# Graph attention and a mixture of experts: the maximum of the weights over partitions through a store and a load

## What was changed

GpSimd no longer takes the maximum over partitions. The sync engine stores the three values of each partition to DRAM, waits for the store, and loads all 384 values back to every partition; it does so in the odd step, behind its load of x and its store of the attention's result, and ahead of its load of the adjacency. VectorE reduces the 384 values to three itself, and works out the scales later in its odd step, behind the statistics and the attention weights of that step.

```diff
+    wtop = nc.dram_tensor("wtop", [1, P * 3], F32).ap()
+        wtops = sb("wtops", [P, P, 3])
...
+            def spread_wmax(it):
+                sp.wait_ge(wmax_ready, it + 1)
+                sp.dma_start(wtop.rearrange("a (p m) -> (a p) m", p=P), wmax[:]).then_inc(wtop_stored, 16)
+                wait_apart(sp, wtop_stored, 16 * it + 16)
+                after(sp, wmaxa_ready, it)
+                sp.dma_start(wtops[:].rearrange("p q m -> p (q m)"), wtop.to_broadcast([P, P * 3])).then_inc(wtop_loaded, 16)
...
                 if Group(q, k - 2).exists(NG):
                     store_x1(Group(q, k - 2))
+                if k % 2 == 1 and here.exists(NG):
+                    spread_wmax(here.pair)
                 if Group(q, k + 1).exists(NG):
                     load_adj(Group(q, k + 1))
...
-            def max_over_partitions(e):
-                wait_apart(pool, wmax_ready, e + 1)
-                v.partition_all_reduce(wmaxa[:], wmax[:], P, RMAX).then_inc(wmaxa_ready, 1)
...
                     if last.exists(NG):
                         dispatch(last, 0, 2)
-                    if here.exists(NG):
-                        max_over_partitions(here.pair)
...
             def weights_max(it):
                 dve.wait_ge(w_loaded, 48 * (it + 1))
-                if not (isinstance(it, int) and it == 0):
-                    dve.wait_ge(wmaxa_ready, it)
+                after(dve, wtop_stored, 16 * it)
                 v.tensor_reduce(wmax[:], wst[:], AX_X, ALU.max, apply_absolute_value=True).then_inc(wmax_ready, 1)

             def weights_scale(it):
                 cw.begin(it)
+                dve.wait_ge(wtop_loaded, 16 * (it + 1))
+                v.tensor_reduce(wmaxa[:], wtops[:].rearrange("p q m -> p m q"), AX_X, ALU.max).then_inc(wmaxa_ready, 1)
                 dve.wait_ge(wmaxa_ready, it + 1)
...
                 if back.exists(NG):
                     residual(back, 0)
-                if odd and here.exists(NG):
-                    weights_scale(here.pair)
...
                 if here.exists(NG):
                     attention(here)
+                if odd and here.exists(NG):
+                    weights_scale(here.pair)
                 if front.exists(NG):
                     penalty(front)
```

More of the change, by code:

```diff
@@ L11 @@
 AX_X = mybir.AxisListType.X
-RMAX = bass.bass_isa.ReduceOp.max
 P = 128
@@ L321, in gat_moe_kernel @@
         wmaxa_ready = sem("wmaxa_ready")
+        wtop_stored = sem("wtop_stored")
+        wtop_loaded = sem("wtop_loaded")
         wscale_ready = sem("wscale_ready")
@@ L530, in dispatch @@
                                          oob_is_err=False).then_inc(scattered[2 * g.pair_slot + p], 16)
-            def max_over_partitions(e):
-                wait_apart(pool, wmax_ready, e + 1)
-                v.partition_all_reduce(wmaxa[:], wmax[:], P, RMAX).then_inc(wmaxa_ready, 1)
             pool.wait_ge(consts_ready, 4)
             def step(q, k):
-                front2, here, back = Group(q, k + 2), Group(q, k), Group(q, k - 1)
+                front2, back = Group(q, k + 2), Group(q, k - 1)
                 odd = k % 2 == 1
```

## The program it belongs to

```python
x = x + gnn(layernorm(x), adj, W, a)       # e = leaky_relu(Wh1 + Wh2^T); softmax where adj > 0.5; elu(att @ Wh)
x = x + ffn(layernorm(x), Wg, bg, W1, W3, W2)

def ffn(x):
    logits = xt @ Wg + bg
    top_vals, top_idx = jax.lax.top_k(logits, 2)
    gate_w = zeros((T, 8)).at[arange(T)[:, None], top_idx].add(softmax(top_vals))
    for w1, w3, w2, g in zip(W1, W3, W2, gate_w.T):   # W1, W3: 256 x 512, W2: 512 x 256
        y = y + g[:, None] * ((silu(xt @ w1) * (xt @ w3)) @ w2)
    return y
```

## The kernel as it stood

| | us |
|---|---|
| median of three runs | 979.08 (977.85 to 980.16) |
| the profiled execution, its own time | 975.99 |
| its span in the profile | 974.2 |
| TensorE busy | 834.9 (86%) |
| VectorE busy | 625.1 (64%) |
| ScalarE busy | 386.6 (40%) |
| GpSimd busy | 468.8 (48%) |

### Its profile

How to read it: one execution, slowest core, us unless ns; L and a number is a source line. 1 busy time by engine, 2 the same in 40 slices (tenths; PEclk the granted TensorE clock), 3 DMA queues, 4 the chain that set the end, 5 groups by cost and what they waited for, 6 DMA issues and landing times.

```text
span 974.2 us, 23623 instructions
## 1 busy us (share of the span) xinstructions
PE 834.9 (86%) x6634; PEld 722.4 (74%) x6635; DVE 625.1 (64%) x1802; ACT 386.6 (40%) x743; POOL 468.8 (48%) x475
## 2 busy tenths in 40 slices
PE   6769775776874609999999999999999999999993
PEld 5557564565653507999899989899899999899983
DVE  3788786696965665466665666666666656666662
ACT  2556544464543304333333333333333333333331
POOL 2011553655636576454545554544445445445544
PEclk9997877977867558999999999999999999999997
DMA  6043542554524355332332333333332333323210
GB/s 173 23 146 104 169 162 94 169 161 146 186 65 148 119 191 148 94 102 83 98 97 76 103 96 87 100 94 95 94 89 82 96 94 97 97 73 102 86 35 2
DMA packets 75420, 104.15 MB, mean 107 GB/s; under 512 B 18926, under 2 KB 57838, under 8 KB 75378
## 3 DMA queue, kind: packets, MB, share of 16 engines
q1 hardware_dynamic: 55026, 51.97, 19.3%
q0 software_dynamic: 19776, 50.63, 15.2%
q10 hardware_dynamic: 576, 1.07, 0.3%
HBM read 60.86 MB, written 46.44 MB: 110 GB/s over the span
## 4 chain that ended last, share of the span: by engine, by line
PE 63%; issue 11%; DVE 11%; POOL 5%; DMA 5%; ACT 2%; SPq 1%; DVEq 0%; POOLq 0%; ACTq 0%
PE bank L1348 12%; PE bank L1349 12%; PE bank L1350 12%; PE bank L1375 6%; PE bank L1376 6%; PE bank L1377 6%; PE bank L1336 3%; POOL disp L528 3%; DMA wst<-in_L_ffn_W_dram 3%; PE bank L1254 2%; DVE wmax L971 2%; DVE wall L990 2%; POOL rs L514 1%; DVE uu L872 1%; DVE st L819 1%
## 5 line engine op out<-in xcount | busy, mean ns | idle before, releaser
L1348 PE MATMUL bank<-rows,wall 128*128 128x256 f16 x1136 | 310.2, 273 | 0.0
L1349 PE MATMUL bank<-rows,wall 128*128 128x256 f16 x1136 | 310.1, 273 | 0.0
L1350 PE MATMUL bank<-rows,wall 128*128 128x256 f16 x1136 | 310.1, 273 | 0.0
L585 POOL DMA_INDIRECT out_dram<-xs,yidx x142 | 144.1, 1015 | 224.5 <-DVE xs L1144 203.2
L578 POOL DMA_INDIRECT xs<-out_dram,yidx x142 | 148.1, 1043 | 71.0 <-issue 41.1
L717 ACT ACTIVATE exh<-xs 128x512 f16<-128x512 f32 x142 | 89.4, 630 | 211.6 <-DVE xs L1129 211.6
L528 POOL DMA_INDIRECT disp<-rows,idx x128 | 134.4, 1050 | 51.2 <-issue 47.8
L1375 PE MATMUL bank<-wall,exh 128*128 x568 | 154.9, 273 | 0.0
L1376 PE MATMUL bank<-wall,exh 128*128 x568 | 154.9, 273 | 0.0
L1377 PE MATMUL bank<-wall,uu 128*128 x568 | 154.8, 273 | 0.0
L1129 DVE SCALAR_TENSOR_TENSOR xs<-bank,tsc,xs 128x512 f32<-128x512 f32 x142 | 106.4, 749 | 44.2 <-ACT xs L711 25.2
(11 more groups left out here) (179 smaller groups left out, 1153.7 us busy)
## 6 DMA issues: line engine op xcount, KB each, us to landing
wst<-in_L_ffn_W_dram SPq DMA_DIRECT2D x24, 512.0 KB
x1s<-disp SPq DMA_DIRECT2D x36, 260.0 KB
whs<-disp SPq DMA_DIRECT2D x35, 260.0 KB, 2.9
xs<-in_x_dram SPq DMA_DIRECT2D x16, 512.0 KB, 5.2
out_dram<-x1s SPq DMA_DIRECT2D x16, 512.0 KB, 4.7
xs<-out_dram,yidx POOLq DMA_INDIRECT x142, 2.8
out_dram<-xs,yidx POOLq DMA_INDIRECT x142
adjs<-in_adj_dram SPq DMA_DIRECT2D x16, 128.0 KB, 6.2
```

The lines of the kernel that those rows point to most:

```text
L585: v.indirect_dma_start(out_rows, bass.IndirectOffsetOnAxis(ap=yidx[t % 4][:, j:j + 1], axis=0), yr[t % 2][:, j, :], None, bounds_check=T - ...
L1348: v.matmul(dst, hi, xhi[s][:, k, :], start=(k == 0), stop=False)
L1349: v.matmul(dst, hi, xlo[s][:, k, :], start=False, stop=False)
L1350: last = v.matmul(dst, lo, xhi[s][:, k, :], start=False, stop=(k == KD - 1))
```

## Expected

Up to about 360 us VectorE and GpSimd were taken to bound the kernel in turn, then TensorE. Savings of 30 us in six pairs and 12 us in the tail sum to 42 us, giving 937 us, range 921 to 954.

## On the chip

Faster: a run takes 3.6% less time than it did.

The changed kernel takes 943.21 us (median, 942.27 to 944.08) where the kernel before takes 979.37 in the same comparison: a ratio of 0.9637, with a 95% interval from 0.9617 to 0.9657, or about 36 us less. The profiled executions have spans of 974.2 and 940.4 us.

A forecast was written before the change was run, and what follows sets the result against it.

The forecast's parts named there:

- The direction: Whole kernel: faster by over 0.2%, chance 0.94; within 0.2%, 0.02; slower by over 0.2%, 0.04.
- the two gaps: GpSimd idles 5.90 us ahead of its maximum and about 7 us ahead of its next power operation; the change removes both.
- the places of the gain: 30 us in the six pairs that precede the last stretch, and 12 us in that stretch on GpSimd.
- the 30 us of the loop: Six pairs ahead of the last stretch: 5 us saved in each, from VectorE's 7.04 us wait for GpSimd shrinking.
- The gain in a pair: In a pair VectorE's wait falls from 7.04 to some 1.5 us, and its added reduction costs about 0.55: 5 us saved.
- The load of the maxima: Sync engine's new round trip: store and load at 2.9 us each, about 1 us of issue, rows arriving near 230.2 us.
- new reduction: VectorE's reduction of 384 elements: about 0.55 us, estimated from 0.40 us for one of 256 in the trace.
- The work moved into the wait: VectorE's statistics and attention weights, now first, take 1.7 us while the rows arrive; some 1.5 us of waiting remain.
- The tail: Last stretch, where the chain runs through GpSimd: gaps of 7.05 and 6.75 us, of which 12 us are counted as gain.
- The way to a slower kernel: Sync engine's order: store, load and adj at 6.2 us each delay adj's penalty in eight pairs, giving about 1016 us.

## Looking back

### Why the forecast of 937 us came near, and where its terms were off

The forecast was 937 us, with a range from 921 to 954; 943.2 us were measured. The direction, the two gaps and the places of the gain were right. One step of the argument was not, and several sizes were off.

**The main cause.** Before the change GpSimd was the full engine of the loop from the third pair of groups on. Its maximum over partitions takes 0.38 us, but GpSimd stands still for about 6 us ahead of it and for about 7 us ahead of the next power operation. Its timeline in the kernel before:

```profile
233.64 0.38 POOL L534 PARTITION_ALL_REDUCE wmaxa<-wmax  x1 [5.90 <-issue]
...
249.53 1.68 POOL L514 TENSOR_TENSOR rs<-ve,half 128x8 f32<-128x8 f32 x1 [7.30 <-issue]
...
273.91 0.38 POOL L534 PARTITION_ALL_REDUCE wmaxa<-wmax  x1 [6.11 <-issue]
```

With the gaps, 16 scatters and two power operations, a pair takes it about 40 us (39.6 to 41.8 from one maximum to the next), and from 100 us on it waits for no other engine longer than 0.3 us. The change takes the operation off GpSimd, and both gaps go with it. Two runs show that this is the cause: with the operation run again on GpSimd, its result read by nobody, and the new store and load kept, the kernel took 980.2 us, a ratio to the kernel before of 1.0008 (0.9987 to 1.0028); with the operation replaced by an addition of the same tile, and no store or load at all, it took 921.0 us, and both gaps were gone. The Trainium skill, in "GPSIMD Engine Reference", section "Instruction dispatch", says that the first call to freshly loaded code on this engine pays about 6 us with no instruction visible in the profile. The idle 5.8 to 6.1 us ahead of the operation in the last six pairs before the change agree with that figure; that they are such a load is not shown by a run.

**The step that failed: which gain is whose.** The forecast took the 30 us of the loop from the length of VectorE's wait for GpSimd, and counted GpSimd's own gaps only in the tail. But with GpSimd's operation run again beside the new path, VectorE's wait for the maxima fell from 46.1 to 8.5 us and the time did not move, for VectorE and ScalarE then waited for GpSimd's power operation instead (13.6 and 33.7 us between 60 and 320 us; none and 6.9 us before the change). The wait was the sign of a full engine, not the cost itself. That the sum still came near is partly luck: the wait happened to measure how far VectorE's own work fell short of GpSimd's 40 us. The pair of 39.96 us without the wait of 7.04 us is 32.9 us, and with the addition on GpSimd, where VectorE has no such wait, the same pair takes 32.3 us.

**The gain in a pair: 5 us forecast, 4.5 measured in a full pair and 4.0 in the mean of seven.** The interval from one reduction of the weights to the next fell from 39.96 to 35.46 us in the sixth pair, and from 38.1 to 34.2 us in the mean; the early pairs, in which GpSimd was not yet full, gained less (the second 0.6 us). The load of the maxima was taken as 2.9 us and lands after 4.6 us; the store was taken as 2.9 us too, and lands after 2.3 us in the median (2.44 us in the chain of waits of the pair at 240 us). From the end of the reduction of the weights to the maxima in SBUF there it is 7.6 us, against 6.8 forecast. VectorE waits 15.3 us for the eight loads, 1.9 us each on average where 1.5 were forecast, and its new reduction takes 0.66 us, not 0.55.

**The work moved into the wait: right.** The statistics and attention weights that now come ahead of the scales were taken as 1.7 us that fill the wait. With the scales back at their old place the kernel took 957.4 us, 14.2 us more than the changed one, or 1.8 us a pair.

**The tail: 12 us forecast, 11.0 measured.** The forecast counted 12 us of two gaps on GpSimd, 7.05 and 6.75 us, in the last stretch of the chain. The first of them lies ahead of the last reduction of the weights, so the tail begins earlier than the cut at that reduction, which shows 9.8 us. Before the change the chain passes to GpSimd behind the addition of the residual that VectorE starts at 278.64 us, 87.5 us ahead of TensorE's first work of the second part; after the change the same addition, at 255.07 us, stands 76.4 us ahead of it. Three gaps are gone there, not two: the one of 6.13 us ahead of the last maximum over partitions was left out of the forecast. Not all of them is gained, as GpSimd now waits for VectorE ahead of power operations (3.43 and 2.44 us) and has two gaps of 3.6 us ahead of scatters. By this cut the loop gains 26.6 us, where 30 were forecast.

**The start: 3.0 us that no term had.** The first reduction of the weights starts at 35.7 us, not at 32.7. The last section says what the traces show of that.

**The way to a slower kernel did not come about.** The forecast named one: the load of the adjacency, queued behind the store and the load of the maxima, would come late. It does stand behind them in every second step, but it lands after 5.0 us where it took 6.2 before, and VectorE never waits for it. The store and the load together do set VectorE's remaining wait. The 921.0 us of the kernel with the addition on GpSimd, which has neither the round trip nor the reduction of 384 values (and leaves out the maximum over partitions), lie 22 us below the changed kernel. In the traces 17.3 us of the difference lie in the seven pairs and 3.2 us in the tail: about that much is what the new path still costs. Another 3.1 us lie at the start, ahead of the first reduction.

### What to carry to other kernels

Count an operation by what its engine does around it: here 0.38 us of a reduction over partitions held GpSimd for some 13 us, seen only as idle time with no releaser ahead of it and ahead of the next power operation. When one engine waits for another, ask whether the other is full over the whole period; if so, taking the wait away without freeing that engine moves nothing, as the run that kept GpSimd's operation beside the new path showed (ratio 1.0008). A round trip through DRAM of 384 values took 7.6 us, and loading a quarter of the bytes took only 0.5 us off, so the place to save is work that can stand in that time: 1.7 us of it moved there was worth 14 us over eight pairs.

### What the runs showed of the hardware that was not expected

The load of one row of 384 values to all partitions lands after 4.6 us (192 KB written to SBUF), and with a quarter of the bytes still after 4.1 us, while loads of 260 KB from as many rows as they fill land after 2.9 us in the kernel before. Those loads run in the second part, where the DMA engines are less busy (0.33 of their time from 370 to 900 us there, against 0.55 from 100 to 280 us in the changed kernel), and the load of the adjacency, 128 KB in the first part, takes 5.0 us. Whether the single row or the other transfers make the load slow is open.

The gaps of GpSimd around the maximum over partitions leave no packets in the page's instruction queues that would tell of them: of the two, q14 has 26 packets before and 25 after the change, and q8 has the same row in both, with and without the operation:

```profile
q8 instruction: 16, 0.26, 0.1%
```

The 3.0 us at the start begin with TensorE: eight matmuls of the same line and form take 2.01 us before the change and 3.75 us after it (timelines of TensorE, the line's number moved by the edit):

```profile
20.61 2.01 PE L1254 MATMUL bank<-waug,xT 128*128 128x258 f32 x8 [0.69 <-ACT xT L627]
```

```profile
20.75 3.75 PE L1262 MATMUL bank<-waug,xT 128*128 128x258 f32 x8 [0.69 <-ACT xT L634]
```

The eight ahead of them take 3.81 us in both. The granted clock reads 1.00 of full speed (its upper level, 2.4 GHz) for the stretch from 10 to 24 us in both traces, and no instruction that the change adds or moves runs so early. These eight make 1.9 of the 3.0 us; the rest comes with eight later ones of the line, which take 2.56 us before the change and 3.69 us after it (granted clock 0.59 and 0.69 from 30 to 33 us). In the traces of the two kernels with the operation run again and with the addition in its place, where GpSimd still works on the maxima, these eight take 2.01 us as before the change, and the first reduction of the weights starts at 33.8 and 32.6 us; in those with the scales at their old place and with a quarter of the load they take 3.81 us, and it starts at 35.6 and 35.9 us. What decides between the two is open.
